# Masking and head sums of the mixed attention values: one unit per step, or two units every second step

**Trace summary.** One profiled execution on the slowest core, in us unless ns is written; L12 is line 12 of the kernel. 1 busy time (PEld: TensorE's weight loads), 2 busy tenths in 40 slices (PEclk: granted clock), 3 DMA queues, 4 the chain that ended last, 5 costly groups with the idle time before them and its releaser, 6 DMA issues.

```text
span 840.4 us, 38036 instructions
## 1 busy us (share of the span) xinstructions
PE 741.0 (88%) x12926; PEld 647.6 (77%) x12926; DVE 687.3 (82%) x3700; ACT 473.3 (56%) x1792; POOL 278.3 (33%) x692
## 2 busy tenths in 40 slices
PE   4466899999999999999999999999999998737985
PEld 2134899998899999998999999999999986515343
DVE  3845788888888888888988888888999977647695
ACT  2544366666666666666666666666565555115311
POOL 2330333334333333344333333333333341012440
PEclk9877599999999999999999999999999998655899
DMA  7100000000000000000000000000000000000000
GB/s 254 28 1 2 3 15 12 12 12 12 12 25 12 12 12 12 12 12 15 3 16 23 12 12 12 12 12 0 3 0 0 0 0 2 0 0 1 1 19 32
DMA packets 13185, 13.54 MB, mean 16 GB/s; under 512 B 2300, under 2 KB 12376, under 8 KB 13144
## 3 DMA queue, kind: packets, MB, share of 16 engines
q1 hardware_dynamic: 13144, 13.01, 5.0%
HBM read 11.96 MB, written 1.05 MB: 15 GB/s over the span
## 4 chain that ended last, share of the span: by engine, by line
PE 62%; DVE 21%; ACT 7%; issue 5%; POOL 2%; SPq 1%; DMA 1%; DVEq 0%; POOLq 0%; ACTq 0%
PE bank_A L1326 8%; PE bank_M L1313 6%; PE bank_S L1313 5%; PE bank_Z L1257 4%; PE bank_R L1275 4%; PE bank_O L1338 4%; PE bank_N L1285 4%; PE bank_P L1299 4%; PE bank_R L1257 3%; PE bank_A L1329 3%; PE bank_O L1337 2%; PE bank_R L1224 2%; DVE hp L860 2%; DVE nsum L860 2%; DVE ar_x L1008 2%
## 5 line engine op out<-in xcount | busy, mean ns | idle before, releaser
L500 POOL TENSOR_TENSOR qb<-qT,cf 128x128 f32<-128x128 f32 x256 | 120.0, 475 | 123.2 <-DVE hp L891 90.7
L1326 PE MATMUL bank_A<-Cm,pr 128*128 128x64 f32 x768 | 128.8, 277 | 0.5 <-ACT As L614 0.3
L1326 PEld LDWEIGHTS bank_A<-Cm,pr 128*128 128x128 f32 x768 | 106.8, 193 | 18.0 <-DVE Cm L930 1.2
L614 ACT COPY As<-bank_A 128x192 f32<-128x192 f32 (+1 forms) x256 | 88.1, 344 | 37.5 <-PE bank_A L1329 35.8
L1257 PE MATMUL bank_Z<-hp,whp 128*128 128x32 f16 x2048 | 93.1, 184 | 0.0
L1338 PE MATMUL bank_O<-As 128*128 128x64 f32 x512 | 92.7, 263 | 0.0
L1275 PE MATMUL bank_R<-hp,whp 128*128 128x32 f16 x2192 | 84.5, 182 | 8.5 <-DVE hp L891 6.0
L1285 PE MATMUL bank_N<-hp,whp 128*128 128x16 f16 x2048 | 89.4, 173 | 0.0
L598 ACT ACTIVATE tz<-zsum 128x8 f32<-128x8 f32 x256 | 53.8, 210 | 45.4 <-DVE zsum L860 45.4
L1338 PEld LDWEIGHTS bank_O<-As 128*128 128x128 f32 x512 | 78.9, 194 | 0.4 <-issue 0.2
L1313 PE MATMUL bank_S<-ar_k,qb 128*128 128x128 f32 (+1 forms) x256 | 74.4, 373 | 5.0 <-POOL qb L500 4.9
(11 more groups left out here) (348 smaller groups left out, 2180.6 us busy)
## 6 DMA issues: line engine op xcount, KB each, us to landing
ar_att<-in_L_ffn_wg SPq DMA_DIRECT2D x8, 256.0 KB, 2.6
ar_att<-in_L_ffn_wu SPq DMA_DIRECT2D x8, 256.0 KB, 2.7
ar_att<-in_L_ffn_wd SPq DMA_DIRECT2D x8, 256.0 KB, 2.7
xtb<-in_x SPq DMA_DIRECT2D x4, 256.0 KB, 5.0
out<-ar_v SPq DMA_DIRECT2D x32, 32.0 KB, 1.8
ar_whh<-in_L_cond_W_hh SPq DMA_DIRECT2D x1, 768.0 KB, 4.5
ar_wih<-in_L_cond_W_ih SPq DMA_DIRECT2D x1, 768.0 KB, 6.2
cf<-in_consts SPq DMA_DIRECT2D x1, 571.0 KB, 4.8
```

Source lines behind the costliest of these rows:

```text
L500: g.tensor_tensor(qb[:, n % 4], qT[:, h, :, b].unsqueeze(1).broadcast_to([P, SM, U]), C["qmask"].unsqueeze(2).broadcast_to([P, SM, U]), AL ...
L614: a.copy(As[:, p, 0:w], bA[:, 0:w]).then_inc(at_cp, 1)
L1326: mm(bA[:, c * 64:(c + 1) * 64], pr[:, n % 2, c * P:(c + 1) * P], Cm[:, n % 2], start=True, stop=True)
```

**Old kernel.**

- time, median of 3 runs: 838.96 us (837.05 to 840.28)
- time of the profiled execution: 842.43 us
- its span: 840.4 us
- PE busy: 741.0 us (88%), 12926 matmuls
- DVE busy: 687.3 us (82%), 3700 instructions
- ACT busy: 473.3 us (56%)
- POOL busy: 278.3 us (33%)
- chain that ended last: PE 62%, DVE 21%, ACT 7%, issue 5%
- stretch 88 to 398 us (L = 128): PE, DVE busy: 292.70, 270.45 us of 310
- stretch 398 to 705 us (L = 256): PE, DVE busy: 303.55, 271.61 us of 307

**Computes.**

```python
# GRU over 256 time steps, batch 4, width 256
r = sigmoid(i_r + h_r); z = sigmoid(i_z + h_z)
n = tanh(i_n + r * h_n)
h_new = (1.0 - z) * n + z * h
# differential attention on the GRU's outputs: 16 heads of 8 + 8, causal, with rope
attn1 = causal_attn(q1, k1, v); attn2 = causal_attn(q2, k2, v)
attn = rms_norm(attn1 - lam * attn2, ln_w, ln_b) * (1.0 - LAMBDA_INIT)
x = x + attn.reshape(b, s, D) @ Wo
# then: a pooled attention over blocks with a layer norm, and 8 quantized experts of which a token uses one
x = x + ffn(cond2(x))
```

**Modification.** Bank_O now holds two units side by side, 64 columns for each half of the heads. `mix` of the even unit waits until the pair before has been read; that of the odd unit does not wait again. VectorE masks both units in one instruction in the odd steps, on 128 columns, and adds their heads in one instruction that writes 16 columns of `AT`. In even steps neither is done. The sums moved from ahead of the state's operations to behind them.

```diff
-        om = sb("om", [P, 2, 8, U])
+        om = sb("om", [P, 2, KC, 8, U])
...
             def own_products(v, s, n, L):
 
                 dve.wait_ge(o_mm, v(s - L_P - 7))
-                TT(om[:, n % 2], bO[:, 0:64].rearrange("p (h q) -> p h q", h=8),
-                   C["hmask"].unsqueeze(2).broadcast_to([P, 8, U]), ALU.mult).then_inc(o_rd, 1)
+                TT(om[:, n // KC % 2], bO[:, 0:KC * 64].rearrange("p (x h q) -> p x h q", x=KC, h=8),
+                   C["hmask"].unsqueeze(1).unsqueeze(3).broadcast_to([P, KC, 8, U]), ALU.mult).then_inc(o_rd, KC)
 
             def own_sums(v, s, n, L):
                 b, h = at_unit(n)
                 dve.wait_ge(o_rd, v(s - L_P - 7))
-                if n == 0:
+                if n == KC - 1:
                     past(dve, aa_rdy, v(-16))
-                nc.vector.tensor_reduce(AT[:, h].rearrange("p (q b) -> p q b", b=B)[:, :, b],
-                                        om[:, n % 2].rearrange("p h q -> p q h"), AX_X, ALU.add).then_inc(att_done, 1)
+                nc.vector.tensor_reduce(AT[:].rearrange("p k (q b) -> p k q b", b=B)[:, :, :, b],
+                                        om[:, n // KC % 2].rearrange("p x h q -> p x q h"), AX_X, ALU.add).then_inc(att_done, KC)
...
                     own = unit(s, L_P, L, Lp)
+                    if own and own[0] % KC != KC - 1:
+                        own = None
...
                     if recurrence:
                         update(v, s)
-                    if own:
-                        own_sums(v, s, *own)
                     if recurrence:
                         state(v, s)
                         v(s + 3)
+                    if own:
+                        own_sums(v, s, *own)
...
                 pe.wait_ge(at_cp, v(s - L_O - 7))
-                past(pe, o_rd, v(s - L_O - 8))
+                past(pe, o_rd, v(s - L_O - 8 - h))
+                to = bO[:, h * 64:(h + 1) * 64]
                 if L > P:
-                    mm(bO[:, 0:64], v0[:, b, h, :], As[:, n % 2, 0:64], start=True, stop=False)
-                mm(bO[:, 0:64], As[:, n % 2, w:w + P], As[:, n % 2, w - 64:w], start=(L == P),
+                    mm(to, v0[:, b, h, :], As[:, n % 2, 0:64], start=True, stop=False)
+                mm(to, As[:, n % 2, w:w + P], As[:, n % 2, w - 64:w], start=(L == P),
                    stop=True).then_inc(o_mm, 1)
```

**Predicted.** The step-by-step recurrence bounds the loop, its chain of waits 62% on PE; about 95 pairs at 0.08 to 0.14 us give +8 to +13 us, less a few where PE waited: +7, so 846 us, range 834 to 857.

**After the run.** New time over old: 1.0367, so slower.

The kernel after takes 868.33 us (867.68 to 872.33, 4 runs) against 838.38 us in the same comparison, a ratio of 1.0367 with a 95% interval of 1.0339 to 1.0395: 30 us slower.

A forecast was written before the change was run, and what follows sets the result against it.

The forecast's parts named there:

- one of a block's four pairs: In each block of eight steps, one pair's delay was taken as absorbed, since PE then also does the projections.
- the sum behind the state: Joined sum after the state in odd steps: 0.32 us less about 0.08 overlap pushes maxima and R's scan back 0.24 us.
- The gain ahead of the state: Taking the head sum out ahead of the state's scan brings that scan forward by only 0.03 to 0.09 us.
- the 0.14 of the forecast: Net delay for a pair of steps: +0.24 us behind the state, less two times 0.05 ahead of it.
- TensorE's lead: PE's own lead hides part of the other pairs' delay, leaving about 95 pairs at 0.08 to 0.14 us.
- The way to the other side: PE hides the delays, state scans start 0.05 us sooner: some 9 us saved, 830 us; faster by over 0.5%: 0.20.

**Why the forecast had the direction right and the size wrong.**

The forecast was 846 us, in a range of 834 to 857. Slower was right; 868.33 us lies far outside, since one mechanism was not seen and one was undersized. The cause of the 30 us is the place of the head sums: behind the state they hold up GpSimd's copy of the states at each block's end and lengthen VectorE's work in the steps. With single sums, every one behind the state and nothing joined, the kernel took 866.1 us against 838.7.

**Missed: the last sum of a block holds up GpSimd, and with it TensorE.** The forecast counted the cost of one of a block's four pairs as absorbed, since TensorE then also does the projections. That is the pair of step 7, ahead of the projections, and it is the dearest. GpSimd's copy of the finished sums (`gather`) waits for the last head sum, and its copy of the block's states to hist (`keep`), which the projections need, is behind it in GpSimd's program order. With the sum ahead of the state, hist could start 0.31 us after the state's last operation; with the joined sum behind it, 0.90 us. TensorE's idle time ahead of its projections went from 0.7 to 9.4 us. With `keep` put ahead of `gather`, and nothing else changed, it was 0.7 us again, and the time fell from 868.3 to 854.1 us. The reverse shows it too: with only the last head sum of each block moved behind the state, the kernel before took 848.6 us, 10 more. **So about 14 of the 30 us, give or take 5, come from this one order, a term that the forecast had put at nothing.**

**Right in kind, undersized: the sum behind the state is not hidden.** The forecast said that a head sum ahead of the state's scan fills a wait for the tanh, that taking it out brings 0.03 to 0.09 us, and that the sum behind the state delays maxima and the scan of R. The traces agree on the kind: the way from the candidate's scan to the state's went from 0.59 to 0.54 us in most even steps, the state's scan gained 30 us of idle time ahead of it, and the joined sum starts 0.30 us ahead of the reciprocal. The sizes were off. The joined sum, put at 0.32 us from a point between a reduce of 64 elements and a contiguous maximum over 256, took 0.38, and pushed what follows by 0.30 us and not 0.24. The gain ahead of the state, put at 0.05 us in each step, was 0.05 in even steps only; in odd ones the joined masking (0.27 us for 0.20) made the way 0.03 us longer, 0.62 for 0.59. By these rows a pair costs 0.30 - 0.02 = 0.28 us (an estimate), twice the 0.14 of the forecast. It then let the pairs lose part of their delay to TensorE's lead and came to +7 us in all. With GpSimd's copy of the states first, which takes away the hold at the block's end, blocks of eight steps were 0.1 us longer than before in the first half, and in the second 0.8 us (with expert weights) and 0.6 us (without). So the delay in the steps was hidden almost whole in the first half, where TensorE had been busy 94% of the time, and not in the second, where it had been busy 99%. With the states' copy first and the sum cut to 8 elements (159 ns) the kernel took 843.4 us, against 854.1 with the whole sum: some 11 us for the length of the sum, and 4 us for the longer masking, the shared bank and what is left of the sum. The three steps, 14, 11 and 4 us, are successive differences down to the time before, so that they add up is no test of them. The margin of each is 3 to 5 us, by the intervals of the runs, and some 3 us of the loss is granted clock in the first half.

**The place alone would have been enough.** The kernel with single sums behind the state, 866.1 us, is within 3 us of the joined one. Joining did not cure this and has a cost of its own where the sums are ahead: there the joined kernel took 857.0 us, because with masking and sum of two units it is 0.84 to 0.94 us between the two scans of an odd step, where one unit's fit in 0.59, and the even step can give back only down to 0.54. A joined sum alone between the scans of the even step was too long as well (0.71 to 0.90 us, 860.8 us in all).

**The way to the other side did not come.** It was that TensorE, 99% busy, hides the delays. (The 99% is that of the stretch from 398 to 705 us, 303.55 of 307 us; the slices of the page show no more than "90% or more".) Its share of the chain fell from 62% to 26%: it was busy and just in time, with no reserve. VectorE's 22 us of saved work brought nothing, since the work saved stood in a wait. The Trainium skill ("Perfetto Trace Analysis", Optimizing Scalar/DVE Operations) says that grouping into larger operations can raise throughput if the engine is saturated, and that where it isn't but causes bubbles elsewhere, breaking instructions up may let work be done sooner. The runs agree: two sums of 269 ns became one of 380 ns, but VectorE was busy 82% and not saturated, and no time was won; and with the sums ahead of the state in both, the kernel with one unit in each step took 838.7 us and the joined one 857.0.

The Trainium skill ("VectorE: DVE Perf Modes", The TRN2 errata) describes a fixed latency for each instruction with operands in SBUF. The head sums agree: 8 elements took 159 ns, 64 took 269, 128 took 380, which is 1.7 to 2.0 ns for each element more, so some 145 of the 159 ns do not grow with the size (an estimate from these three).

The last 4 us are not masking and bank in general: with the sum of 8 elements and the states' copy first, blocks without expert weights took 18.78 and 19.51 us, and 18.78 and 19.48 before. Only the ten or so blocks with them were longer, 20.30 for 19.94, and 0.30 us of that is a scan of the state in step 4 that ran beside a GpSimd instruction and took 0.48 us for 0.18. The change had shifted the two onto each other. In the second half such lengthened instructions of the state's update add up to 3 us before and 7 after. That the overlap is the cause was not tested, as no run moved GpSimd's work away.

What stays open: that test; how the 11 us divide between the sum's length and the clock; and how much of the first half's growth is its clock, which dipped in three stretches instead of one.

**What to carry to other kernels.**

In a recurrence, ask of each instruction on the side which wait it fills: work that stands in front of an operation that waits for another engine is free up to that wait's length (here masking and sum of one unit, instructions of 0.20 and 0.27 us, cost 0.05), and the same work behind it, or twice of it at every second step, is not. Before an instruction is moved back, follow its semaphore into the other engines' program order: the one that waits for it may have the next thing that everybody needs right behind. If the order of two independent instructions on that engine can be chosen, the one with waiting consumers goes first.

**What was not expected of the hardware.**

The rate of a reduce depends on how it is laid out. The head sums cost (380 - 269) / 64 = 1.7 ns for each element more, and the maxima, over contiguous elements of a bank into one column, (416 - 281) / 128 = 1.05 ns by the groups of the kernel after. The two differ in stride, in source and in the number of outputs, and these runs do not part them.

The short instructions of the state's update take longer only where a GpSimd instruction runs beside them. The scaling of the gate ahead of the state's scan (8 elements, line 879) took 161 to 178 ns in the 201 steps of the kernel before in which none did, and 155 to 462 ns, 276 in the mean, in the other 55. In all eight traces none without such an overlap took more than 178 ns. The state's two scans show the same, up to 0.47 and 0.50 us with an overlap and never above 0.21 without. The head sums do not: in the kernel after they took 377 ns in the mean with an overlap and 383 without. So a change that only shifts VectorE against GpSimd can change what an instruction costs; that it is the overlap that does it is read from this coincidence and was not tested.
